# Causal attention scores on TensorE: padded full-array products against one product per head on its own 64 rows

## The diff under test

`scoresT` and `scores_first` now multiply each head alone, on its own 64 rows and into its own PSUM bank, straight from `qT` and `kT`; `qZ`, `kZ` and the DMA copies into them are gone. `qT` is double buffered, and the maxima land in its last row of each half, which the first product leaves out (63 rows). The tails (keys 128 and up) of `scoresT` are gathered over two groups, and so are their `exps` and `select`. The bank order and the order of the reductions on DVE change with it. `project` takes the low weights on all 128 rows.

```diff
@@ -173,10 +173,8 @@
             sq = sb0("sq", [P, 2, 2, H, HD])
             qkv = sb0("qkv", [P, 4, 2, 4, H, HD + 1])
 
-            qT = sb0("qT", [P, H // 2, TE], F32R)
+            qT = sb0("qT", [P, 2, H // 2, TE], F32R)
             kT = sb0("kT", [P, 2, H // 2, TE], F32R)
-            qZ = sb0("qZ", [P, 2, H // 2, TE], F32R)
-            kZ = sb0("kZ", [P, 2, H // 2, P], F32R)
             mxT = sb0("mxT", [H // 2, 2, T], F32R)
 
 
...
-        SETS = ((0, 1, 2), (3, 4, 5))
-
-        SBANK = (6, 7, 0, 1, 2, 3, 1, 0, 2, 3, 1, 5)
-
-        MAX_OF = (2, 4, 5, 6, 7)
+        SETS = ((0, 1), (3, 4))
+
+        TAILS = (2, 5)
+
+        FIRST = ((6, 1), (1, 3))
+
+        HALVES = ((7, 0), (2, 3), (0, 2), (1, 5))
 
         W = (6, 7)
...
-            sp.wait_ge(s_kz, 1)
-
-            def pad(dst, src, pairs, s):
-
+
+            def max_rows(m, par, half):
+
+                sp.wait_ge(mxT_ready, m * 2 + half + 1)
                 for c in range(2):
-                    rows = slice(c * P // 2, c * P // 2 + P // 2)
-                    sp.dma_start(dst[rows, c, pairs, :].bitcast(F32), src[rows, pairs, :].bitcast(F32)).then_inc(s, 16)
-
-            def max_rows(m, half):
-
-                sp.wait_ge(mxT_ready, m * 2 + half + 1)
-                sp.wait_ge(qZ_loaded, m * 32 + 32)
-                for c in range(2):
-                    row = c * P // 2 + 3 * HD
-                    sp.dma_start(qZ[row:row + 1, c, 4 * half:4 * half + 4, 0:T].bitcast(F32),
+                    row = c * P // 2 + P // 2 - 1
+                    sp.dma_start(qT[row:row + 1, par, 4 * half:4 * half + 4, 0:T].bitcast(F32),
                                  mxT[c:H // 2:2, half, :].bitcast(F32)).then_inc(mx_loaded[half], 16)
 
             def step(n, r):
 
-                par = 1 - r % 2
                 if there(n - 2):
-                    max_rows(n - 2, 1)
-                if there(n - 1):
-                    for half in range(2):
-                        sp.wait_ge(kT_ready, n * 4 + 2 * half - 2)
-                        pad(kZ, kT[:, par, :, 0:P], slice(4 * half, 4 * half + 4), kZ_loaded[half])
-                    if there(n - 2):
-                        sp.wait_ge(t_done, n * 12 - 12)
-                    else:
-                        sp.wait_ge(qT_ready, n * 4)
-                    pad(qZ, qT, slice(0, H // 2), qZ_loaded)
+                    max_rows(n - 2, r % 2, 1)
                 if n >= -3 and there(n + 3 + XB):
                     sp.wait_ge(tok_done, n * 2 + 8)
                     load_x(n + 3 + XB)
                 if there(n - 1):
-                    max_rows(n - 1, 0)
+                    max_rows(n - 1, 1 - r % 2, 0)
             images(sp, step)
 
...
@@ -477,14 +454,17 @@
 
             def select(m, i):
 
-                wait(e_done, m * 12 + 3 * i + 2)
+                wait(e_done, m * 12 + (2, 4, 8, 10)[i])
                 v = p0[:, i, :, 0:P]
                 g.affine_select(out=v, in_=v, compare_op=ALU.is_ge, fill=0.0, base=0,
                                 pattern=[[0, HG], [1, P]], channel_multiplier=-1).then_inc(m_done, 1)
-                wait(e_done, m * 12 + 3 * i + 3)
-                v = p1[:T1, i, :, :]
+
+            def select_tails(m, u):
+
+                wait(e_done, m * 12 + 6 * u + 6)
+                v = p1[:T1, 2 * u:2 * u + 2, :, :].rearrange("p i h t -> p (i h) t")
                 g.affine_select(out=v, in_=v, compare_op=ALU.is_ge, fill=0.0, base=0,
-                                pattern=[[0, HG], [1, T1]], channel_multiplier=-1).then_inc(m_done, 1)
+                                pattern=[[0, 2 * HG], [1, T1]], channel_multiplier=-1).then_inc(m_done, 1)
 
             def k_weighted(m, r, t):
...
@@ -559,8 +539,10 @@
                     norm(n + 2)
                 if there(n - 2):
                     select(n - 2, 1)
+                    select_tails(n - 2, 0)
                     select(n - 2, 2)
                     select(n - 2, 3)
+                    select_tails(n - 2, 1)
                 if there(n):
                     k_weighted(n, r, 1)
...
@@ -606,15 +586,17 @@
 
             def exps(m, i):
 
-                b0, b1, b2 = SETS[i % 2]
-                for jj in range(2):
-                    act.wait_ge(t_done, m * 12 + 3 * i + jj + 1)
-                    s.activation(p0[:, i, 2 * jj:2 * jj + 2, :],
-                                 ps[:, (b0, b1)[jj], 0:2 * TE].rearrange("p (a b) -> p a b", b=TE)[:, :, 0:T],
+                for c in range(2):
+                    act.wait_ge(t_done, m * 12 + (0, 2, 6, 8)[i] + c + 1)
+                    s.activation(p0[:, i, c:HG:2, :],
+                                 ps[:, SETS[i % 2][c], 0:2 * TE].rearrange("p (a b) -> p a b", b=TE)[:, :, 0:T],
                                  ACT.Exp).then_inc(e_done, 1)
-                act.wait_ge(t_done, m * 12 + 3 * i + 3)
-                s.activation(p1[:T1, i, :, :], ps[:T1, b2, 0:4 * E1].rearrange("p (a b) -> p a b", b=E1)[:, :, 0:T1],
-                             ACT.Exp).then_inc(e_done, 1)
+                if i % 2:
+                    for c in range(2):
+                        act.wait_ge(t_done, m * 12 + 3 * i + c + 2)
+                        to = p1[:T1, i - 1:i + 1, :, :].rearrange("p i (x c) t -> p c (i x) t", c=2)[:, c]
+                        s.activation(to, ps[:T1, TAILS[c], 0:4 * E1].rearrange("p (a b) -> p a b", b=E1)[:, :, 0:T1],
+                                     ACT.Exp).then_inc(e_done, 1)
 
...
@@ -955,18 +934,20 @@
                     v.tensor_tensor(att[:M, t, :].rearrange("p (h d) -> p h d", d=HD), ctx_of(t)[:, :, 0:HD], r,
                                     ALU.mult).then_inc(att_ready, 1)
 
-            def max_first(m, i, k):
-
-                dve.wait_ge(s_done, m * 12 + k)
-                v.tensor_reduce(mx[:, 0, 4 * i:4 * i + 4], ps[:, SBANK[3 * i], :].rearrange("p (a b) -> p a b", b=P),
-                                AX.X, ALU.max, negate=True).then_inc(s_max, 1)
+            def max_first(m, u, k):
+
+                for c in range(2):
+                    dve.wait_ge(s_done, m * 12 + k + c)
+                    v.tensor_reduce(mx[:, 0, 8 * u + c:8 * u + 8:2],
+                                    ps[:, FIRST[u][c], :].rearrange("p (a b) -> p a b", b=P),
+                                    AX.X, ALU.max, negate=True).then_inc(s_max, 1)
 
             def max_halves(m, i, k):
 
                 for c in range(2):
                     dve.wait_ge(s_done, m * 12 + k + c)
...
@@ -1091,7 +1072,6 @@
                     embed_copy(n + 3, 1 - r % 2, 1)
                 if there(n - 1):
                     max_first(n - 1, 0, 1)
-                    max_first(n - 1, 1, 2)
                 if there(n):
                     k_sum(n, r, 0)
                 if there(n - 1):
@@ -1100,7 +1080,7 @@
                 if there(n):
                     k_sum(n, r, 1)
                 if there(n - 1):
-                    max_first(n - 1, 2, 7)
+                    max_halves(n - 1, 2, 7)
                 if there(n + 2):
                     hn_apply(n + 2, 0)
                     hn_apply(n + 2, 1)
@@ -1108,8 +1088,7 @@
                     hn_high_part(n + 2, 1)
                 if there(n - 1):
                     mxT_copy(n - 1, 0)
-                    max_halves(n - 1, 2, 8)
-                    max_first(n - 1, 3, 10)
+                    max_first(n - 1, 1, 9)
                     max_halves(n - 1, 3, 11)
 
             images(dve, step)
...
@@ -1256,43 +1235,43 @@
                 for f in range(FT):
                     for w in (w_high, w_low):
                         for g in range(2):
-                            rows = slice(0, P) if w is w_high else slice(g * P // 2, g * P // 2 + P // 2)
                             bank = ps[:M, PB(m)[t][g], :].rearrange("p (s f e) -> p f s e", s=4, f=FT)
-                            mm = t_.matmul(bank[:, f], hnT[rows, 2 * f + g, t * P:t * P + M],
-                                           w[rows].rearrange("p s h d -> p s (h d)"),
+                            mm = t_.matmul(bank[:, f], hnT[:, 2 * f + g, t * P:t * P + M],
+                                           w[:].rearrange("p s h d -> p s (h d)"),
                                            start=w is w_high, stop=w is w_low)
                             if f == FT - 1 and w is w_low:
                                 mm.then_inc(qkv_done, 1)
 
+            def row_group(c):
+                return slice(c * P // 2, c * P // 2 + P // 2)
+
             def scoresT(m, par, i):
 
-
-                n = m * 12 + 3 * i
-                b0, b1, b2 = SETS[i % 2]
-
-                def products(b, x_, j, keys, queries, last):
-                    M, N = keys.stop - keys.start, queries.stop - queries.start
-                    mm = t_.matmul(ps[:M, b, x_ * 2 * N:x_ * 2 * N + 2 * N].rearrange("p (a b) -> p a b", b=N),
-                                   kT[:, par, j, keys], qZ[:, :, j, queries], start=x_ == 0, stop=last)
-                    if last:
```

(205 more changed lines are left out.)

## What the kernel has to compute

```python
q = jnp.concatenate([q_c_norm, q_r], axis=-1)
k = jnp.concatenate([k_c_norm, k_r], axis=-1)
scores = jnp.einsum('bhqd,bhkd->bhqk', q, k) * scale
causal = jnp.triu(jnp.full((t, t), -jnp.inf, dtype=scores.dtype), k=1)
attn = jax.nn.softmax(scores + causal, axis=-1)
ctx = jnp.einsum('bhqk,bhkd->bhqd', attn, v_c)
out = jnp.einsum('bhtd,od->bhto', ctx, W_O)
return out.transpose(0, 2, 1, 3).reshape(b, t, d)
```

## Where the time went without the edit

| | before |
|---|---|
| time, three runs | 530.91, 532.44, 552.73 us; median 532.44 us |
| span of the profiled execution, slowest core | 528.9 us (cores: 523.7 to 528.9) |
| PE busy | 476.7 us (90%), 4024 instructions |
| PE weight loads | 381.6 us (72%) |
| DVE busy | 429.4 us (81%) |
| ACT busy | 321.4 us (61%) |
| POOL busy | 313.7 us (59%) |
| chain that ended last | PE 47%, DVE 24%, ACT 11%, POOL 9%, issue 8%, DMA 1% |
| `scoresT` (L1275) | 256 matmuls, 49.0 us busy |
| `scores_halves` (L1377) | 256 matmuls of 64 rows x 198 columns, median 255 ns each |
| `project` (L1261) | 128 with the high weights (median 306 ns), 128 with the low (379 ns) |
| row maxima on DVE | L968: 128 x 553 ns; L961: 64 x 680 ns |

### One profiled run, no edit

How to read it: one execution, slowest core, us unless ns; L and a number is a source line. 1 busy time by engine, 2 the same in 40 slices (tenths; PEclk the granted TensorE clock), 3 DMA queues, 4 the chain that set the end, 5 groups by cost and what they waited for, 6 DMA issues and landing times.

```text
span 528.9 us, 11373 instructions; the slowest of 8 cores (523.7 to 528.9 us)
## 1 busy us (share of the span) xinstructions
PE 476.7 (90%) x4024; PEld 381.6 (72%) x4024; DVE 429.4 (81%) x990; ACT 321.4 (61%) x738; POOL 313.7 (59%) x446
## 2 busy tenths in 40 slices
PE   3998899999999999999999879989799997899982
PEld 3978778787697886877868758767676675666652
DVE  7668867979788788797797986877899998768885
ACT  0073677676685776757767657756757673466560
POOL 9256484775956859658577594584484443314453
PEclk9997899999998999989999895999999997999995
DMA  8434241452432524423124122244000000110002
GB/s 213 130 92 104 76 119 41 110 126 66 109 77 83 131 51 109 100 75 80 41 64 104 41 63 53 57 100 104 2 2 1 0 1 24 41 59 1 0 26 98
DMA packets 26721, 36.67 MB, mean 69 GB/s; under 512 B 2264, under 2 KB 22184, under 8 KB 26664
## 3 DMA queue, kind: packets, MB, share of 16 engines
q1 hardware_dynamic: 26664, 35.93, 27.4%
HBM read 11.13 MB, written 3.23 MB: 27 GB/s over the span
## 4 chain that ended last, share of the span: by engine, by line
PE 47%; DVE 24%; ACT 11%; POOL 9%; issue 8%; DMA 1%; POOLq 0%; DVEq 0%; ACTq 0%
PE ps L1218 13%; PE ps L1314 7%; PE ps L1261 5%; ACT p L612 5%; DVE th L1131 4%; PE ps L1275 4%; DVE hnS L888 4%; PE ps L1630 3%; PE ps L1323 3%; PE ps L1640 3%; DVE mx L961 2%; POOL qkv L498 2%; POOL p L482 2%; POOL qkv L496 2%; DVE u L1141 2%
## 5 line engine op out<-in xcount | busy, mean ns | idle before, releaser
L544 POOL TENSOR_TENSOR x_low<-X,x_high 128x394 fp32r<-128x394 f32 x44 | 47.0, 1089 | 69.0 <-DVE x_high L1032 69.0
L1218 PE MATMUL ps<-xb,w_tok 128*128 128x196 f32 x384 | 86.5, 361 | 0.0
L496 POOL TENSOR_TENSOR qkv<-qkv,early 128x256 f32<-128x256 f32 (+1 forms) x32 | 23.1, 722 | 83.6 <-DVE qkv L927 83.6
L968 DVE TENSOR_REDUCE mx<-ps 69x2 f32<-69x396 f32 x128 | 64.8, 553 | 3.3 <-PE ps L1367 3.0
L1218 PEld LDWEIGHTS ps<-xb,w_tok 128*128 128x128 f32 x384 | 67.1, 204 | 0.1
L612 ACT ACTIVATE p<-ps 128x394 f32<-128x394 f32 x128 | 57.7, 514 | 5.2 <-PE ps L1275 4.3
L482 POOL TENSOR_SCALAR_AFFINE_SELECT p<-p 128x512 f32<-128x512 f32 x64 | 43.9, 686 | 26.7 <-ACT p L612 26.7
L961 DVE TENSOR_REDUCE mx<-ps 128x4 f32<-128x512 f32 x64 | 42.3, 680 | 19.0 <-PE ps L1360 18.8
L631 ACT ACTIVATE sq<-ps 128x256 f32<-128x256 f32 (+1 forms) x64 | 24.5, 383 | 47.6 <-PE ps L1261 47.6
L1275 PE MATMUL ps<-qZ,kT 128*128 128x396 f32 (+1 forms) x256 | 49.0, 325 | 1.7 <-ACT qT L605 0.9
L1275 PEld LDWEIGHTS ps<-qZ,kT 128*128 128x128 f32 (+1 forms) x256 | 38.7, 172 | 7.1 <-issue 1.8
(11 more groups left out here) (166 smaller groups left out, 1313.8 us busy)
## 6 DMA issues: line engine op xcount, KB each, us to landing
qZ<-qT SPq DMA_DIRECT2D x32, 396.0 KB, 5.2
xb<-in_x SPq DMA_DIRECT2D x16, 588.0 KB, 6.5
kZ<-kT SPq DMA_DIRECT2D x64, 128.0 KB, 2.5
out<-h SPq DMA_DIRECT2D x8, 256.0 KB
out<-h SPq DMA_DIRECT2D x8, 138.0 KB
qZ<-mxT SPq DMA_DIRECT2D x64, 3.1 KB
feed<-in_feed SPq DMA_DIRECT2D x1, 582.5 KB, 11.5
w_tok<-in_w_tok SPq DMA_DIRECT2D x1, 512.0 KB, 7.8
```

The source lines that it names most:

```text
L968: v.tensor_reduce(mx[:T1, 1, 4 * i + c:4 * i + 4:2], ps[:T1, SBANK[3 * i + 1 + c], 0:2 * TE].rearrange("p (a b) -> p a b", b=TE), AX.X, AL ...
L1218: mm = t_.matmul(ps[:, W[ft], 0:NP], w_tok[:, k, ft * P:ft * P + P], xb[:, m % XB, k, :], start=k == 0, stop=k == KT - 1)
```

## Timing with the edit

New time over old: 1.098, so slower.

The changed kernel took 583.2 us (four runs, 580.1 to 583.7) where the kernel before took 531.7 us: 1.098 times as long, 95% interval 1.095 to 1.102. One of the four runs of the kernel before (552.7 us) was in a slower state, with the cores of one die at a lower granted clock, and the ratio is of the other, fast runs. The forecast was 524 us, within 511 to 538.

What follows compares the result with a forecast made beforehand. Sixteen image steps with TensorE nearly always busy were taken as the bound. On the chain 0.45 - 0.4 + 0.3, about 0.35 us per step, made 6 us, plus 2 us of TensorE work elsewhere: 524 us, range 511 to 538.

Steps and rivals of the forecast that it cites:

- The image steps and TensorE bound the kernel: Sixteen image steps, about 22 us each: TensorE nearly always busy, about half of the chain that ended last on it.
- The projection saves 0.9 us per step, 0.45 us of it on the chain: Projection: without alternating 128 and 64 rows, eight products need 0.85 us, not 1.34; about 0.45 us saved per token tile.
- The scores' products bring nothing: scoresT and first products: heads overlap, but row switches of about 0.35 us in and out offset it; counted as zero.
- Nobody on the chain waited for the copies: DMA copies of q and k: nothing on the chain waited for them, so no gain was counted for removing them.
- Moved work: 0.4 us more on DVE, 0.3 us less on POOL: Per step: two DVE reductions of 553 ns replace one of 0.68 us; gathered POOL tails give about 0.3 us back.
- The way to the other side: Switches cost in full at three scoresT sites, 1 us per step, about 540 us; slower by over 2% had chance 0.12.

## Review

### Why the prediction was wrong

**Main cause.** The change put two groups of score products on TensorE in places where their PSUM banks were not yet reduced, ahead of work that needed neither the banks nor the maxima. The third group waited 1.6 us in each image step for the fifth reduction of DVE (26.3 us over the run), the fourth 0.6 us (8.9 us), and TensorE was at half clock (1.2 instead of 2.4 GHz) for 137 us of the run instead of 52. With only these two groups moved behind the context products and the second projection, and their reductions on DVE accordingly, the kernel took 529.4 us instead of 583.2: 53.8 us back, all of the 51.5 us that were lost and a little more. Idle time fell by 25.6 us and the time at half clock by 64 us. If work at half clock takes twice as long, the clock gives back up to 32 us, an estimate; with the 25.6 us it makes up the 53.8 us that were measured. That the clock's part follows from the idle time was shown by itself: with unneeded products put into the wait, which stayed as long as it was, the kernel took 562.5 us, 20.7 us less. The length of an image step (from the first product of the weighted sum `pv` of one image to that of the next) says the same. On the mean of the first ten steps and the eight cores it is 24.9 us in the changed kernel, 23.0 us with the wait filled, all at full clock, and 21.0 us with the two groups moved. So of the 3.9 us about 1.9 are the clock, and 2.0 the waits and the order of the work. How much of the 2.0 us comes from the reductions having moved on DVE as well wasn't separated.

The same rule stands in the Trainium skill, "TensorE: Matmul & The Clock Gate", section "HAM oscillation — how this bites in real kernels": waits between bursts of products let the clock fall, and each next burst starts slow. By that rule what follows the wait had to be quicker with the wait filled; the trace agrees, the median of the unchanged product of `pv` was 535 ns behind the idle time and 330 ns behind the filled one. In the start of the burst the trace differs from it: the first microsecond behind the wait still ran at full clock.

Point by point:

- *The image steps and TensorE bound the kernel.* Right. The difference arose between the first and the last image (318 us before, 374 us after), and on TensorE.
- *The projection saves 0.9 us per step, 0.45 us of it on the chain.* Right in mechanism, but mis-sized. The eight products took 1.08 us on the chain instead of 1.34, so 0.26 us, and with this part alone an image step at full clock fell from 21.2 to 20.9 us. The whole kernel still gained 10.3 us (520.0 us), more than the 7 us that 0.45 us in 16 steps make. That it comes near is partly luck: the first `pv` product came 3.8 us earlier and the last five steps took 2.2 us less (means of the eight cores), and neither was in the sum.
- *The scores' products bring nothing, as the switch between 128 and 64 rows eats what the overlap of the heads gives.* Right for the switch and the overlap: each group of `scoresT` on 64 rows starts 0.23 us later behind a 128-row product and is 0.17 us shorter for four products; with both groups of score products moved, the kernel took 529.4 us with `scoresT` on 64 rows and 530.4 us with it on 128. Not right for TensorE's time: the kernel before made both heads with one product of 396 columns, and split into one product per head, on either number of rows, `scoresT` with the embedding groups around it takes 6.9 us of TensorE per step instead of 6.0. That a full-clock step is no longer for it (20.9 us, as with the projection's part alone) goes with TensorE's waits there: with the projection's part alone the second projection waited 19.5 us in the run for the maxima, with both groups moved 1.5 us. The page "TensorEngine Tiling (Array Packing)" of the Trainium skill, section "Tiling Modes", has it that "Changing tiling mode (not just tile) drains the TensorE"; the 0.23 us by which each 64-row group starts later, put down to no other engine, agree with it.
- *Nobody on the chain waited for the copies.* Nothing speaks against it: 21.4 MB less moved on the queue, and with the waits put right the kernel was still not faster than before.
- *Moved work: 0.4 us more on DVE, 0.3 us less on POOL.* This is the step that failed. The prediction priced the moved work by the length of the reductions and left out which TensorE instruction waits for which of them. The list of waits in the diff had it: the group in front of the context products waited for the second reduction before and for the fifth after. In place of a cost of 0.1 us per step the runs show 3.9 us, of waits and of the half clock behind them (24.9 us per step against 21.0 with the two groups moved). What the 0.4 and the 0.3 us came to by themselves wasn't measured.
- *The way to the other side, 540 us by 1 us per step for the switches between 64 and 128 rows.* The right side, but the wrong mechanism for most of it and, at 8 us, a sixth of the size. TensorE does spend 0.9 us more per step at these places, but `scoresT` on 128 rows, without the switch there, spends it too and won nothing back on the slowest core.

A rest of 9 us: with the order put right the kernel took 529.4 us, while the projection's part alone took 520.0 us. The traces show where it lies, here over the eight cores of one execution each:

| | step at full clock | first `pv` product | last five of the 15 steps | of these at half clock |
|---|---|---|---|---|
| before | 21.2 us | 71.4 to 74.0 us | 94.8 to 98.8 us | 7 to 17 us |
| projection's part alone | 20.9 us | 67.6 to 70.3 us | 93.4 to 97.2 us | 3 to 14 us |
| changed, both groups moved | 20.9 us | 70.5 to 73.7 us | 100.3 to 105.0 us | 38 to 51 us |
| the same, `scoresT` on 128 rows | 20.8 to 20.9 us | 69.9 to 73.9 us | 92.0 to 103.6 us | 0 to 38 us |

The step at full clock is the same. The rest arises in the last five steps (7.9 us on the mean of the cores) and ahead of the first `pv` product (2.6 us); the first ten steps together win 1.5 us back. In the last five steps it goes with the half clock: in one and the same execution of the 128-row kernel the three cores with 0 to 3 us of it took 92.0 to 93.4 us, and the five with 31 to 38 us took 101.6 to 103.6. The wait of the first products for the exponentials of the third group, which hold bank 1, isn't the reason: with `scoresT` on 128 rows it fell from 7.0 to 0.3 us, and the step at full clock by less than 0.1 us. What brings the clock down in the last steps, and why the 64-row form has it on every core, stays open.

### What to carry to other kernels

When a change moves buffers between the uses of a full PSUM, write for every product which reduction or read it now waits for, and what stands behind it in the same engine's order; a wait of 1.6 us in a step of 25 stopped everything behind it. Count such a wait twice on TensorE, for the idle time and for the work that then runs at half clock (here 2.0 and 1.9 us of a step); filling a wait that can't be removed is a quick test of the second part. Price a two-part change part by part: here the small part won 10 us and the large one lost 63. And look at the cores and at the ends of the pipeline one by one: the last 9 us were in no step of the middle.

### What the runs showed of the hardware

The clock falls late: in the step shown, TensorE was idle from about 250 to 252 us at full clock, and the granted clock was 0.50 from 253 to 256 us, when TensorE was fully busy again. So the slow products are not the ones next to the wait in time, and a look at the wait alone misses them.

Two heads on their own 64 rows do overlap. In the kernel with both groups moved, the timeline of TensorE shows eight products of 128 columns 0.47 us ahead of the next group:

```profile
218.50 0.66 PE L1334 MATMUL ps<-kT,qT 63*128 63x128 f32 x8 [0.56 <-ACT p L591]
218.97 0.39 PE L1361 MATMUL ps<-kT,qT 63*69 63x198 f32 x4
```

and in the kernel in which the first products of the even heads stand alone, ahead of the wait for the exponentials, four of one head:

```profile
201.22 0.64 PE L1328 MATMUL ps<-kT,qT 63*128 63x128 f32 x4
```

Less the last product's own 0.27 us, it is 56 ns from one start to the next for the eight of two heads (0.39 us over seven) and 123 ns for the four of one head, all on the same 64 rows (0.37 us over three). So two heads go through in about the time of one.

The change from 128 to 64 rows shows as a start that comes 0.23 us later, at each of the 33 places where `scoresT` follows an embedding product, in the changed kernel as in the one with both groups moved.
